# A vision tower in one kernel: merging two accumulators in DRAM, masking inside the maximum, and slot tables four tiles at a time

### What is the reference?

```
scores = einsum('bqhd,bkd->bhqk', q, k) * scale
scores = where(causal, scores, finfo.min)
h = h + softmax(scores) @ v ... @ c_proj_w.T + c_proj_b     # of layernorm(h)
```

```
scores = sqrt(softplus(flat @ router_w.T))
_, idx = top_k(scores + expert_bias, 4)           # probabilities: chosen scores over their sum
expert(x) = (silu(clip(x @ wg.T, -7, 7)) * clip(x @ wu.T, -7, 7)) @ wd.T
out = sum over chosen experts of p * expert(x) + shared expert(x);   h = h + out
```

### What does the change do?

Five things are changed. (1) A chunk of 16 channels goes to every eighth partition of `H` rather than to 16 adjacent ones; the parameters are laid out in that order beforehand. (2) In attention the mask is an fp32 tile, and one DVE instruction adds it to the negated scores, writes the result `sm` to SBUF and gives its minimum, the negated maximum; ACT takes the exponential from `sm`, and PE's next use of a bank waits for the maximum rather than the exponential. The mask matmul is gone, `nmax` has two buffers. (3) At the start of the route stage the statistics have parts of two and five tiles; odd tiles are normalized by ACT, even ones by DVE; the memsets, and with them the stores of zeros, come behind; softplus, which now overwrites the source of the zeros, waits for these stores. (4) For the slot tables DVE compares four tiles in one instruction, ACT scales; the row comparisons of tiles 0 to 7 are made by DVE, the others by POOL, with a buffer for every tile; PE makes the table in two calls after `down(3)` and `down(4)`. (5) After the last slot, eight DMAs add `acc2` to `acc` directly in DRAM, 272 rows each; the loads, the scatter-adds and the table of row numbers are gone.

```diff
-                    sp.dma_start(tiles[i0:i0 + IC, p], hs[p, i0:i0 + IC]).then_inc(h_loaded, 16)
+                    sp.dma_start(tiles[ch:NI:CHUNKS, p], hs[p, i0:i0 + IC]).then_inc(h_loaded, 16)
...
-        nmax = sb("nmax", [128, 4])
+        nmax = sb("nmax", [128, 2, 4])
+        sm = inputs["watt"][:].rearrange("q k d -> q (k d)")[:, 0:8 * NK].rearrange("q (g m k) -> q g m k", g=2, m=4)
...
-                            pe.wait_ge(exp_done, it * (4 * GROUPS) + 4 * g + m + 1)
+                            pe.wait_ge(max_done, it * (4 * GROUPS) + 4 * g + m + 1)
...
                             if p == 0:
-                                nc.tensor.matmul(S[m][:, 0:keys], qT[:, b % 2, m, 0:128], kz[:, b % 2, j, :],
-                                                 start=True, stop=False, skip_group_check=True)
+                                last = nc.tensor.matmul(S[m][:, 0:keys], qT[:, b % 2, m, 0:128], kz[:, b % 2, j, :],
+                                                        start=True, stop=True)
                             else:
                                 for q_, k_ in ((qh, kh), (qh, kl), (ql, kh)):
-                                    nc.tensor.matmul(S[m][:, 0:keys + 1], q_[:, b % 2, m, :], k_[:, b % 2, j, :],
-                                                     start=(q_ is qh and k_ is kh), stop=False, skip_group_check=True)
-                            nc.tensor.matmul(S[m][:, keys - 128:keys], identb[:], maskb[:], start=False, stop=True,
-                                             skip_group_check=True).then_inc(sc_full, 1)
+                                    last = nc.tensor.matmul(S[m][:, 0:keys + 1], q_[:, b % 2, m, :], k_[:, b % 2, j, :],
+                                                            start=(q_ is qh and k_ is kh), stop=(q_ is ql))
+                            last.then_inc(sc_full, 1)
 
                     def transpose_probs(g):
                         n, j = divmod(g, 4)
...
-                            A.activation(pg[:, g % 2, m, 0:keys], S[m][:, 0:keys], ACT.Exp, bias=nmax[:, m:m + 1],
+                            A.activation(pg[:, g % 2, m, 0:keys], sm[:, g % 2, m, 0:keys], ACT.Exp, scale=-1.0,
+                                         bias=nmax[:, g % 2, m:m + 1],
...
-                            V.tensor_reduce(out=nmax[:, m:m + 1], in_=S[m][:, 0:keys], axis=AX.X, op=ALU.max,
-                                            negate=True).then_inc(max_done, 1)
+                            first = NK - keys
+                            dve.sem_inc(dve_turn, 1)
+                            V.tensor_tensor_reduce(sm[:, g % 2, m, 0:keys], S[m][:, 0:keys], mask[:, first:first + keys],
+                                                   -1.0, 3.0e38, ALU.add, ALU.min, nmax[:, g % 2, m:m + 1]).then_inc(max_done, 1)
...
-    STATS = [range(t, min(t + 6, NT)) for t in range(0, NT, 6)]
-    SB = 6
+    STATS = [range(0, 2)] + [range(t, t + 5) for t in range(2, NT, 5)]
+    SB = 12
+    HALF = 8
...
-                sp.wait_ge(dve_step, 1)
-                sp.dma_start(T["x2"][TOKENS:TOKENS + 128, :], zero[:]).then_inc(zero_done, 16)
+                sp.wait_ge(zeroed, 1)
+                sp.dma_start(T["x2"][TOKENS:TOKENS + 128, :], zero).then_inc(zero_done, 16)
...
-                pe.wait_ge(rank_read, 1)
-                table(range(0, SB))
                 gate_up(4)
                 down(3)
-                table(range(SB, 2 * SB))
+                pe.wait_ge(rank_read, 1)
+                table(range(0, HALF))
                 down(4)
-                table(range(2 * SB, NT))
+                table(range(HALF, NT))
                 pe.wait_ge(info_ready, 1)
                 for k in range(2):
...
+                def normalize(t):
+                    k = [p for p, part in enumerate(STATS) if t in part][0]
+                    act.wait_ge(shift_ready, k + 1)
+                    A.activation(xa[:, t, 0:DM], H[:, t, :], ACT.Identity, bias=nmr[:, t:t + 1],
+                                 scale=rstd[:, t:t + 1]).then_inc(xa_ready, 1)
+
+                normalize(1)
...
+                            if t % 2 == 0 and t + 3 < NT:
+                                normalize(t + 3)
...
+                def select_slots(g):
+                    tiles = GROUPS[g]
+                    act.wait_ge(eq_ready, g + 1)
+                    if tiles[0] >= SB:
+                        act.wait_ge(table_used, 1)
+                    t0 = tiles[0] % SB
+                    A.activation(slotsel[:, t0:t0 + len(tiles), :, 0, :], eqs[g % 2][:, 0:len(tiles)], ACT.Copy,
+                                 scale=rowid[:]).then_inc(eq_read, 1)
+                    for k, t in enumerate(tiles):
+                        A.activation(slotsel[:, t % SB, :, 1, :], eqs[g % 2][:, k], ACT.Copy, scale=float(t + 1)).then_inc(slotsel_ready, 1)
+                    act.wait_ge(eq_read, g + 1)
...
+                    if q == 3:
+                        select_slots(0)
+                        select_slots(1)
...
+                    if q == 3:
+                        select_slots(2)
+                for g in range(3, len(GROUPS)):
+                    select_slots(g)
...
-                    for t in STATS[k]:
-                        V.tensor_scalar(xa[:, t, 0:DM], H[:, t, :], mv[:, t, 0:1], rstd[:, t:t + 1],
-                                        ALU.subtract, ALU.mult).then_inc(xn_ready, 1)
+                    V.scalar_tensor_tensor(out=nmr[:, r], in0=mv[:, r, 0], scalar=-1.0, in1=rstd[:, r],
+                                           op0=ALU.mult, op1=ALU.mult).then_inc(shift_ready, 1)
+                    for t in part:
+                        if t % 2 == 0:
+                            V.tensor_scalar(xa[:, t, 0:DM], H[:, t, :], mv[:, t, 0:1], rstd[:, t:t + 1],
+                                            ALU.subtract, ALU.mult).then_inc(xn_ready, 1)
 
                 for k in range(len(STATS) + 1):
...
+                V.memset(zero, 0.0).then_inc(zeroed, 1)
+                V.memset(slot_info[:], 0)
+                V.memset(onesb[:], 1.0)
...
-                def select_slots(tiles):
-                    for t in tiles:
-                        if t >= SB:
-                            dve.wait_ge(table_used, t - SB + 1)
-                        done(V.tensor_tensor(eqs[:], iota[:, 0:NS].unsqueeze(1).to_broadcast([128, 4, NS]),
-                                             posf[:, 0, t, :].unsqueeze(2).to_broadcast([128, 4, NS]), ALU.is_equal))
-                        done(V.tensor_scalar(slotsel[:, t % SB, :, 0, :], eqs[:], rowid[:], None, ALU.mult))
-                        V.tensor_scalar(slotsel[:, t % SB, :, 1, :], eqs[:], float(t + 1), None, ALU.mult).then_inc(slotsel_ready, 1)
-                        dve.wait_ge(slotsel_ready, t + 1)
+                def match_slots(g):
+                    tiles = GROUPS[g]
+                    r, n = slice(tiles[0], tiles[-1] + 1), len(tiles)
+                    if g >= 2:
+                        dve.wait_ge(slotsel_ready, GROUPS[g - 2][-1] + 1)
+                        dve.wait_ge(eq_read, g - 1)
+                    V.tensor_tensor(eqs[g % 2][:, 0:n], iota[:, 0:NS].unsqueeze(1).unsqueeze(1).to_broadcast([128, n, 4, NS]),
+                                    posf[:, 0, r, :].unsqueeze(3).to_broadcast([128, n, 4, NS]), ALU.is_equal).then_inc(eq_ready, 1)
+                def match_rows(tiles):
+                    r, n = slice(tiles[0], tiles[-1] + 1), len(tiles)
+                    V.tensor_tensor(rowsel[:, r], iota[:].unsqueeze(1).unsqueeze(1).to_broadcast([128, n, 4, 128]),
+                                    posf[:, 1, r, :].unsqueeze(3).to_broadcast([128, n, 4, 128]), ALU.is_equal).then_inc(rowsel_ready, n)
 
                 dve.wait_ge(lt_taken, len(GROUPS))
+                dve.wait_ge(zero_done, 32 + 16 * NT)
...
+                match_slots(0)
+                match_rows(GROUPS[0])
+                match_slots(1)
+                match_rows(GROUPS[1])
                 clipped(3)
+                match_slots(2)
                 add_shared(2, 0)
-                select_slots(range(0, SB))
                 add_shared(2, 1)
                 clipped(4)
                 add_shared(3, 0)
-                select_slots(range(SB, 2 * SB))
                 add_shared(3, 1)
-                select_slots(range(2 * SB, 2 * SB + 3))
+                match_slots(3)
+                match_slots(4)
                 add_shared(4, 0)
-                select_slots(range(2 * SB + 3, NT))
-                dve.wait_ge(table_used, NT)
+                dve.wait_ge(table_used, 2)
...
-                for t in range(NT):
-                    if t >= SB:
-                        pool.wait_ge(table_used, t - SB + 1)
+                for t in range(HALF, NT):
                     for k in range(4):
-                        last = P.tensor_scalar(rowsel[:, t % SB, k, :], iota[:], posf[:, 1, t, k:k + 1], None, ALU.is_equal)
-                    last.then_inc(rowsel_ready, 1)
```

(38 more changed lines are left out.)

52 lines of the change are left out of this document (28 added, 24 removed).

### What did one profiled run look like?

The page is one execution under the profiler, slowest core; times in us unless marked ns, Lnnn a source line. Parts: engine busy times, 40 slices in busy tenths (PEclk is TensorE's granted clock), DMA queues, the critical chain, the costliest instruction groups (busy, mean ns, idle before and its releaser), DMA issues. The chain is left out here.

```text
span 1371.7 us, 23002 instructions
## 1 busy us (share of the span) xinstructions
PE 1059.8 (77%) x5647; PEld 648.9 (47%) x5649; DVE 633.5 (46%) x1459; ACT 360.5 (26%) x1030; POOL 427.0 (31%) x602
## 2 busy tenths in 40 slices
PE   0444368888868888859898399999999999999910
PEld 0343367677657777734344144444444444444400
DVE  8999744543426544563986523233232332323300
ACT  2111035454425554513100012222222222222200
POOL 0000032122012221110007634545545455454535
PEclk9766779999979999979999699999999999999965
DMA  4144400000000000041051348666687877656868
GB/s 151 25 69 77 77 1 2 1 1 2 1 3 1 1 1 1 2 141 60 1 193 46 105 103 227 134 183 175 182 227 178 254 197 195 169 132 168 240 170 130
DMA packets 58684, 138.05 MB, mean 101 GB/s; under 512 B 22624, under 2 KB 23648, under 8 KB 53872
## 3 DMA queue, kind: packets, MB, share of 16 engines
q0 software_dynamic: 21744, 51.56, 20.1%
q1 hardware_dynamic: 36864, 85.55, 18.6%
HBM read 180.81 MB, written 44.35 MB: 164 GB/s over the span
## 5 line engine op out<-in xcount | busy, mean ns | idle before, releaser
L1468 PE MATMUL ex_gu<-ex_wt,ex_xT 128*128 x680 | 324.7, 600 | 16.3 <-DVE ex_uc L1547 9.2
L1468 PEld LDWEIGHTS ex_gu<-ex_wt,ex_xT 128*128 128x128 f32 x680 | 121.9, 192 | 146.9 <-issue 146.9
L1535 DVE COPY ex_xT<-ex_tx 128x512 f32<-128x512 f32 x86 | 59.5, 691 | 252.0 <-PE ex_tx L1459 252.0
L1505 PE MATMUL ex_y<-ex_wt,ex_actT 128*128 x336 | 158.1, 593 | 0.0
L1527 ACT ACTIVATE ex_ys<-ex_y,ex_share 128x512 f32<-128x512 f32 x84 | 57.7, 687 | 294.3 <-PE ex_y L1505 287.3
L639 ACT ACTIVATE at_pg<-at_S,at_nmax 128x129 f32<-128x129 f32 (+1 forms) x256 | 104.9, 423 | 72.0 <-DVE at_nmax L751 65.3
L751 DVE TENSOR_REDUCE at_nmax<-at_S 128x1 f32<-128x129 f32 (+1 forms) x256 | 81.9, 353 | 78.2 <-PE at_S L519 72.6
L1562 POOL DMA_INDIRECT ex_xg<-x_rows,ex_gidx x90 | 90.3, 1004 | 73.4 <-POOL ex_gidx L1559 71.3
L1594 POOL DMA_INDIRECT out_dram<-ex_ys,ex_sidx x42 | 67.1, 1597 | 97.0 <-ACT ex_ys L1527 96.2
L329 PE MATMUL ssm_ps<-ssm_v,ssm_q 64*64 64x64 f32 x1024 | 46.6, 273 | 63.5 <-DVEq L287 63.5
L1594 POOL DMA_INDIRECT acc_rows<-ex_ys,ex_sidx x42 | 66.9, 1593 | 82.8 <-ACT ex_ys L1527 77.1
(11 more groups left out here) (305 smaller groups left out, 2020.9 us busy)
## 6 DMA issues: line engine op xcount, KB each, us to landing
ex_wt<-in_wexp_dram SPq DMA_DIRECT2D x89, 1536.0 KB
acc_rows<-rt_zero SPq DMA_DIRECT2D x17, 256.0 KB, 5.2
x_rows<-rt_xa SPq DMA_DIRECT2D x16, 272.0 KB
ex_back<-acc_rows SPq DMA_DIRECT2D x17, 256.0 KB, 5.7
ssm_rows<-ssm_c SPq DMA_DIRECT2D x8, 512.0 KB, 3.8
H<-ssm_rows SPq DMA_DIRECT2D x16, 256.0 KB, 5.6
out_dram<-H SPq DMA_DIRECT2D x16, 256.0 KB
at_watt<-in_watt_dram SPq DMA_DIRECT2D x1, 1536.0 KB, 8.5
```

What stands on the lines that cost most here:

```text
L1468: last = M(gu[n % 2][:], xT[n % 2][:, kc, :], wt[:, bass.ds(base + kc * 2 * FF, 2 * FF)], start=(kc == 0), stop=(kc == KC - 1))
L1505: last = M(yb[n % 2][:], actT[:, c, :], wt[:, bass.ds(base + KC * 2 * FF + c * DM, DM)], start=(c == 0), stop=(c == FC - 1))
L1535: V.tensor_copy(xT[n % 2][:].rearrange("p k t -> p (k t)"), tx[:]).then_inc(tx_taken, 1)
```

### What were the times without the change?

| | |
|---|---|
| median of 3 runs | 1371.49 us (1370.15 to 1372.88) |
| profiled execution, its own time | 1373.46 us |
| span of that execution | 1371.7 us |
| mean granted TensorE clock | 0.916 |
| busy PE / PEld / DVE / ACT / POOL | 1059.8 / 648.9 / 633.5 / 360.5 / 427.0 us |
| chain of waits, by engine | PE 35%, issue 2%, POOL 2%, others 1% or less |
| landing of a store of zeros to acc2 (median from its issue) | 5.2 us |
| landing of a load of acc2 (median from its issue) | 5.7 us |

### Did it help?

The kernel now needs 3.5% less time.

The changed kernel took 1323.36 us (1322.03 to 1326.99, 4 runs) against 1372.18 for the kernel before in the same measurement: ratio 0.9649, 95% interval 0.9625 to 0.9673, or -48.8 us. The forecast was 1335, with a range from 1312 to 1356. The span of the profiled execution fell from 1371.7 to 1325.2, by 46.5.

A forecast was written before the change was run, and what follows sets the result against it. PE was taken to bound experts and lead attention, with the change working mostly where PE idles or waits. Terms -18.5 - 2.4 - 5.8 + 2.4 - 12.2 - 0.4 = -36.9 us gave about 1335, range 1312 to 1356.

The forecast's parts named there:

- The tail: After the last slot: DRAM additions replace SP's loads and POOL's scatter-adds, end from 1365.4 to 1346.9, -18.5 us.
- the 27 us of the transfer: Tail: 4.46 MB of additions, two operands read at the loads' 329 GB/s, between 13.5 and 33.2 us.
- The rival of few DMA engines: Tail: the merge runs on few engines; eight give 1374 us, four 1441; chance 11%.
- My cuts of 68 or 17 pieces: Tail: rows cut into 68 pieces of 8 KB would go to 4 engines each, 17 of 32 KB to one.
- The SSM stage: End of the SSM stage: last two loads of H, spread over partitions, take 1.6 instead of 4.0 us, -2.4.
- Attention: Attention stage: PE's gain of 12.2 us less 6.4 for dearer maxima, -5.8; ends -12.2 and +14.7.
- Half of PE's saving: Attention: of 24.4 us mask matmul time, 12.2 counts; the rest becomes longer waiting before the projection.
- The price of the fused form: Attention: handing over the minimum costs 0.1 us per maximum, four maxima in 16 steps, +6.4 us.
- The rival of a dear maximum: Attention: fused maximum at twice the reduction, attention +14.7, total 1355 us; chance 14%.
- The route stage's start: First router product unmoved (0); then ACT's normalizations delay the copies PE waits for, +2.4 us until softplus.
- The tables: Slot tables: PE's table ends at 758.4 instead of 770.6, -12.2 us, with add_shared(2,0) delayed by about 1.9.
- SP's queue: Experts' first weights no longer stand behind the row table's load of 0.42 us, -0.4.

The follow-up runs named there:

- the merge alone: The kernel before with only the merge of acc2 into acc by DRAM additions, without the table of row numbers: 1348.79 us, ratio 0.9834.
- the copy: The changed kernel with a plain copy in place of the merge's addition, the sum left out: 1314.38 us, ratio 0.9579 to the kernel before.
- ratio alone: The kernel before with only the channels spread to every eighth partition: 1368.53 us, ratio 0.9984.
- the part alone: The kernel before with only the attention part of the change: 1362.04 us, ratio 0.9935.
- without the mask: The kernel before without the mask's 256 matmuls and nothing in their place, scores unmasked: 1363.11 us, ratio 0.9939, attention 415.5 us.
- the one execution profiled of another: The changed kernel with all 17 tiles normalized by VectorE and statistics in parts of six, six and five: ratio 0.9646 to the kernel before.

### Why was the prediction right, and where its sizes were off?

- **The tail** (-18.5; measured -22.4 in the profile, and -22.8 less 0.4 by the ratio of the merge alone). The mechanism, start and order were right. The term mis-sized is the 27 us of the transfer: I let the second operand halve the loads' rate, but the copy and the additions stand at 327 and 211 GB/s, which makes 23.5 us from the first issue on. The rest is the 1 us for the completion: the 6 us of closing work, which I kept, held it already. One reading was off as well: a share of 0.42 from 1364 to 1366 puts the last traffic before at 1364.8, not 1365.4, and by that the term is -17.9. The rival of few DMA engines fell: 1152 packets are eight additions of 128 pieces of 4352 bytes and 16 short ones each, at a DMA share of 1.06. The Trainium skill, "DMA: Bandwidth & Descriptors", section "Why a DMA increments its semaphore by 16 and not by 1", agrees: by its rule an addition goes to the largest number of engines up to 16 that divides the slowest dimension, and 128 is divisible by 16. The section also names an exception on this chip, some direct copies issued by POOL that are spread over 16 engines though 16 does not divide the dimension; which of the two holds here the trace does not tell. My cuts of 68 or 17 pieces were the error.
- **The SSM stage** (-2.4; measured -1.9 from issue to statistic, ratio alone 0.9984, which is -2.2). Right, though the loads did not reach the 329 GB/s that I took: over the best 1.2 us of the last two it is 263 in the changed kernel.
- **Attention** (-5.8; by the ratio of the part alone -8.9, in single executions -6.5 to -10.5). Here two terms came near by luck. Half of PE's saving: forecast 12.2, measured 10.0, but of what did not arrive without the mask, 8.5 us went to waits for banks and only 1.7 to the projection, which I had taken for the whole reason. The price of the fused form: forecast 6.4, measured 3.7 in the twelve middle steps and 6.1 in all, for another reason than I gave: the hand-over costs DVE a pitch of 0.345 instead of 0.33, not 0.1 us, and 2.5 of the 3.7 go with the exponential from SBUF, of which each starts 0.50 us behind the last instead of 0.46 and to which I had given no price. What the forecast let out is the earlier release of the banks, 4.8 us, which it named and gave no value. The rival of a dear maximum fell. The Trainium skill, "VectorE: DVE Perf Modes", section "Two Vector instructions with no wait between them", agrees with the trace in that the fused maximum is two records; the second is 82 ns, mostly beneath the next one.
- **The route stage's start** (0 and +2.4; measured +0.1 and +1.8). Right, and softplus waited for ACT and for no store: the last of them was issued by 622.3 and landed some 3 us later, while softplus began at 635.64.

```profile
635.64 0.73 DVE L1235 SCALAR_TENSOR_TENSOR rt_w<-rt_L 128x544 f32<-128x544 f32 x1 [24.69 <-ACT rt_L L1110]
```

- **The tables** (-12.2; measured -15.6). The steps came in the forecast order, with the forecast delay of add_shared(2,0). The step that failed is the length of gate_up(4), taken over from the trace before with 5.96 us: it stood at a granted clock of 0.60 there, and at 1.00 it is 3.65, which is 2.3 of the 3.4 us (2.1 by the clock; the other 0.2 because 5.96 is the length of the records, while the successor started after 5.79). Most of the rest is that the table matmuls, now 0.09 us each, have no wait left. For down(4) the forecast had the length at the high clock from the start, and was right.
- **SP's queue** (-0.4; measured -0.44). Right.

Together: of the 9.6 us by which the span fell more than forecast, tail and tables hold 7.3, attention 1.5, the route stage's start 0.5, and the stretch to the last gather, which is spread, 1.7; the SSM stage takes 1.5 back.

### What carries over to other kernels?

When a duration is carried from the trace to a new place in the order, look at the granted clock it was measured under: the same matmuls cost 1.6 to 2 times as much behind a row of short waits, and with the waits gone from in front of them gate_up(4) took 2.1 us less and down(4) 1.9, which no wait's length showed. A buffer that is released by an earlier instruction is a term of its own, even where it comes as a by-product of a fusion that costs a good part of what it saves; but it is worth less than the waits it ends (14.3 us of them gave 4.8), since the engine goes on to its next wait. And work at the end of a kernel that waits for a queue it does not need is the cheapest gain: the merge alone gave nearly half of the change.

### What did the runs show of the hardware?

A DRAM-to-DRAM addition runs at 211 GB/s and a copy at 327, and cutting the pieces from 4352 to 2048 bytes leaves the addition at 205; the scatter-adds from SBUF with pieces of the same size went at 134. An exponential that reads SBUF with a scale of -1 took 500 ns for 257 values where the one from PSUM took 477, its accumulator's record 187 instead of 204; back to back they start 0.50 us apart instead of 0.46. The same idle time of 2.90 us on PE was followed by a granted clock of 1.00 in the changed kernel (in five more with its route stage the same matmuls took as long) and of 0.66 in the one execution profiled of another.
